# Order of the split-part work in the expert layers, GpSimd making two experts' parts, bias products placed elsewhere

## The diff under test

In the glu layer `rest_of_weights` moves between `hidden` and `low_hidden`; for the last two experts `hidden(i + 1)` moves ahead of `low_hidden(i)`, with the silu in ScalarE's order moved to match. There too, the high part of the weights of expert 2 is made ahead of the exponentials and the table load, `shares()` goes ahead of `low_hidden(0)`, ScalarE makes the gates' high part, and TensorE runs `gate(i + 1)` ahead of `first(i + 2)`. In the plain layer GpSimd makes the low parts of experts 6 and 7, ahead of its addition to the residual in its order, and ScalarE copies the turned gates. In the relu and plain layers the bias products run ahead of the last expert's second product.

```diff
+    LAST = count - ahead - 1
...
+        ASIDE = (6, 7) if kind == "plain" else ()
...
-            def turn_back():
+            def shared_biases():
                 pe.wait_ge(gate_split, 1)
                 for g in range(NG):
                     for m in range(KC):
                         cols = slice(m * P, (m + 1) * P)
-                        pe.matmul(turned_bank(g)[:, cols], b2[0:E, cols], gate_t[:, half(g)], start=True, stop=False)
-                        if m == 0:
-                            pe.wait_ge(summed, NG * (count - 1) + g + 1)
-                        ins = pe.matmul(turned_bank(g)[:, cols], acc[:, g, cols], core.ident[:, :], start=False, stop=True)
+                        pe.matmul(turned_bank(g)[:, cols], b2[0:E, cols], gate_t[:, half(g)], start=(m == 0), stop=False)
+
+            def turn_back():
+                for g in range(NG):
+                    pe.wait_ge(summed, NG * (count - 1) + g + 1)
+                    for m in range(KC):
+                        cols = slice(m * P, (m + 1) * P)
+                        ins = pe.matmul(turned_bank(g)[:, cols], acc[:, g, cols], core.ident[:, :], start=False, stop=(m == KC - 1))
                     ins.then_inc(y_turned, 1)
...
+                elif i in ASIDE:
+                    pe.wait_ge(aside_low, i - ASIDE[0] + 1)
...
+                    if i == count - 1:
+                        shared_biases()
                     token_second(i)
...
             for i in range(count):
+                if i + 1 < count and weighed[i + 1]:
+                    gate(i + 1)
                 if 2 <= i + ahead < count:
                     first(i + ahead)
-                if i + 1 < count and weighed[i + 1]:
-                    gate(i + 1)
                 second(i)
...
+            if kind == "glu":
+                for i in range(EARLY, ahead + 1):
+                    high_weights(act, i, w_high_ready)
             act.wait_ge(step, 4)
             nc.scalar.activation(e_z[:, :, :], centred[:, :, :], ACT.Exp).then_inc(exped, 1)
             if kind == "glu":
                 act.preload_act_table_set("silu_and_others")
                 core.functions = None
-                for i in range(EARLY, ahead + 1):
-                    high_weights(act, i, w_high_ready)
...
-                elif kind == "glu":
-                    act.wait_ge(h_made, (i + 1) * firsts)
-                    after(act, unit_ready, i - 1)
-                    nc.scalar.activation(act_g[i % 2][:, :], h_bank(i, 0), ACT.Silu).then_inc(h_ready, 1)
+                elif kind == "glu" and i <= LAST:
+                    gate_function(i)
...
+                if kind == "plain" and i + ahead + 1 == count - 1:
+                    act.wait_ge(turned, 1)
+                    nc.scalar.copy(gate_t[:, :], gates_turned).then_inc(gate_split, 1)
                 if not by_token:
+                    if LAST <= i < count - 1:
+                        gate_function(i + 1)
+                    if i == 1:
+                        act.wait_ge(taken, 2)
+                        act.wait_ge(turned, 1)
+                        nc.scalar.copy(gate_parts[:, :], gates_turned).then_inc(taken, 1)
                     act.wait_ge(weighed_ready, i + 1)
...
+        if ASIDE:
+            @block.gpsimd
+            def _(pool):
+                for n, i in enumerate(ASIDE):
+                    pool.wait_ge(w_high_ready, i + 1 - EARLY)
+                    low_weights(nc.gpsimd, i, aside_low)
+                pool.wait_ge(aside_low, len(ASIDE))
...
-                if EARLY <= i < count:
+                if EARLY <= i < count and i not in ASIDE:
...
             rest_of_weights(ahead)
             hidden(0)
+            shares()
             low_hidden(0)
             rest_of_weights(ahead + 1)
-            shares()
             hidden(1)
+            rest_of_weights(ahead + 2)
             low_hidden(1)
-            dve.wait_ge(turned, 1)
-            nc.vector.tensor_copy(gate_parts[:, :], gates_turned).then_inc(taken, 1)
             dve.wait_ge(taken, 3)
             low_part(nc, gate_parts[P // 2:, :], gates_turned[P // 2:, :], gate_parts[P // 2:, :]).then_inc(gate_split, 1)
-            rest_of_weights(ahead + 2)
-            for i in range(count):
-                if gated[i]:
-                    hidden(i)
-                    low_hidden(i)
-                    rest_of_weights(i + ahead + 1)
+            for i in range(2, count):
+                if i <= LAST:
+                    hidden(i)
+                rest_of_weights(i + ahead + 1)
+                if LAST < i + 1 < count:
+                    hidden(i + 1)
+                low_hidden(i)
```

More of the change, by code:

```diff
@@ L1824, in experts @@
                   "y_taken", "summed", "y_turned", "unit_made"))
+        aside_low = weighed_ready
         def h_bank(i, m):
@@ L1981, in _, with gate_function @@
                 core.functions = None
-                for i in range(EARLY, ahead + 1):
-                    high_weights(act, i, w_high_ready)
+            def gate_function(i):
+                act.wait_ge(h_made, (i + 1) * firsts)
+                after(act, unit_ready, i - 1)
+                nc.scalar.activation(act_g[i % 2][:, :], h_bank(i, 0), ACT.Silu).then_inc(h_ready, 1)
             for i in range(count):
@@ L2107, in _ @@
                 add_up(0)
-                dve.wait_ge(turned, 1)
-                nc.vector.tensor_copy(gate_t[:, :], gates_turned).then_inc(gate_split, 1)
+                if kind == "relu":
+                    dve.wait_ge(turned, 1)
+                    nc.vector.tensor_copy(gate_t[:, :], gates_turned).then_inc(gate_split, 1)
                 for i in range(1, count):
@@ L2123, in _ @@
                 return
+            assert not gated[0] and not gated[1] and all(gated[2:])
             rest_of_weights(ahead)
             hidden(0)
+            shares()
             low_hidden(0)
             rest_of_weights(ahead + 1)
-            shares()
             hidden(1)
+            rest_of_weights(ahead + 2)
             low_hidden(1)
-            dve.wait_ge(turned, 1)
-            nc.vector.tensor_copy(gate_parts[:, :], gates_turned).then_inc(taken, 1)
             dve.wait_ge(taken, 3)
             low_part(nc, gate_parts[P // 2:, :], gates_turned[P // 2:, :], gate_parts[P // 2:, :]).then_inc(gate_split, 1)
-            rest_of_weights(ahead + 2)
-            for i in range(count):
-                if gated[i]:
+            for i in range(2, count):
+                if i <= LAST:
                     hidden(i)
-                    low_hidden(i)
-                    rest_of_weights(i + ahead + 1)
+                rest_of_weights(i + ahead + 1)
+                if LAST < i + 1 < count:
+                    hidden(i + 1)
+                low_hidden(i)
             dve.wait_ge(y_made, count)
```

## The program it belongs to

```python
# L3_ffn ("glu"), E=16, top 2, F=128; the shared expert of 256 is run as two of 128
shared = jax.nn.silu(xf @ Sg) * (xf @ Su) @ Sd
probs = jax.nn.softmax(xf @ Wr, axis=-1)
topk_p, topk_i = jax.lax.top_k(probs, K)
cw = jnp.zeros((T, n_exp), x.dtype).at[jnp.arange(T)[:, None], topk_i].add(topk_p)
...
    y = jax.nn.silu(xf @ wg) * (xf @ wu) @ wd
    return (acc + y * c[:, None], None)
...
# L1_ffn ("plain"), 8 experts
all_out = jnp.einsum('bsd,edf->bsef', x, We) + bexp
picked = jnp.take_along_axis(all_out, top_idx[..., None], axis=2)
moe_out = jnp.sum(top_vals[..., None] * picked, axis=2)
```

## Where the time went without the edit

| What | Value |
|---|---|
| median of 3 runs | 536.55 us |
| the profiled execution's own time, and the span of its slowest core (core 5) | 534.6 us, 532.8 us |
| spans of the eight cores | 512.6 to 532.8 us |
| TensorE busy, VectorE, ScalarE, GpSimd (shares of the span) | 92%, 54%, 47%, 13% |
| plain layer's experts in core 5's trace | about 309 to 328 us |
| glu layer's experts in core 5's trace | about 478 to 530 us |
| granted TensorE clock of core 5, mean, and in 490 to 524 us | 0.911, 1.00 |
| TensorE in 490 to 524 us (34 us) | 250 matmuls, busy 32.84 us |
| TensorE idle before the gates' transposes (487.01 us) and before a first product at 490.28 us | 0.45 us, 0.56 us |
| GpSimd's low part, 128x512, in the plain layer | 1.27 us (two in 2.54) |
| VectorE's low part of tokens, 128x256: at 309.60 us, and at 310.18 us beside GpSimd's addition (309.80 to 311.14) | 0.40 us, 1.25 us |

### Profiler output for the unedited kernel

The page is one execution under the profiler, slowest core; times in us unless marked ns, Lnnn a source line. Parts: engine busy times, 40 slices in busy tenths (PEclk is TensorE's granted clock), DMA queues, the critical chain, the costliest instruction groups (busy, mean ns, idle before and its releaser), DMA issues. The chain is left out here.

```text
span 532.8 us, 11362 instructions; the slowest of 8 cores (512.6 to 532.8 us)
## 1 busy us (share of the span) xinstructions
PE 491.6 (92%) x4525; PEld 402.7 (76%) x4525; DVE 287.1 (54%) x790; ACT 247.9 (47%) x582; POOL 68.8 (13%) x112
## 2 busy tenths in 40 slices
PE   8799989998999999999968999999898999888996
PEld 6577867777699987888746788667786577567995
DVE  2767751455487665565543696434402423737875
ACT  4767745343278764666364441311432143145552
POOL 3174001000100004500043110000000050020000
PEclk9989999995999998899997888888888788999999
DMA  6950003550692001000077000200335559100000
GB/s 177 328 184 2 2 3 80 172 161 2 171 319 84 1 1 40 2 1 2 3 249 235 14 2 1 59 1 0 116 132 185 173 149 321 66 0 1 2 1 20
DMA packets 9732, 46.15 MB, mean 87 GB/s; under 512 B 3408, under 2 KB 6096, under 8 KB 7248
## 3 DMA queue, kind: packets, MB, share of 16 engines
q1 hardware_dynamic: 8528, 45.30, 27.2%
q10 hardware_dynamic: 1152, 0.13, 0.2%
HBM read 44.90 MB, written 0.26 MB: 85 GB/s over the span
## 5 line engine op out<-in xcount | busy, mean ns | idle before, releaser
L136 PE MATMUL banks<-sb_zero 128*128 128x256 f32 x162 | 50.3, 434 | 3.5 <-POOLq L209 2.2
L427 ACT ACTIVATE sq<-cen 128x256 f32<-128x256 f32 x32 | 13.2, 416 | 78.1 <-DVE cen L468 77.3
L323 PE MATMUL banks<-x_high,w_high 128*128 128x256 f32 x136 | 40.8, 300 | 2.6 <-DVE w_low L1791 1.7
L1787 ACT CAST w_high<-sb_weights 128x768 fp32r<-128x768 f32 (+2 forms) x34 | 27.8, 830 | 24.9 <-DVEq L196 23.6
L323 PE MATMUL banks<-x_low,w_high 128*128 128x256 f32 x136 | 38.4, 282 | 0.0
L136 PEld LDWEIGHTS banks<-sb_zero 128*128 128x128 f32 x162 | 31.0, 214 | 9.7 <-issue 5.9
L323 PE MATMUL banks<-x_high,w_low 128*128 128x256 f32 x136 | 38.3, 282 | 0.0
L1430 ACT ACTIVATE sb_weights<-sb_weights,neg 128x257 f32<-128x257 f32 x64 | 27.5, 500 | 17.8 <-DVE neg L1503 17.8
L323 PEld LDWEIGHTS banks<-x_high,w_high 128*128 128x128 f32 x136 | 25.8, 190 | 5.6 <-issue 5.2
L1791 DVE TENSOR_TENSOR w_low<-sb_weights,w_high 128x768 fp32r<-128x768 f32 (+2 forms) x29 | 27.8, 959 | 3.0 <-ACT w_high L1787 3.0
L1914 PE MATMUL banks<-sb_weights,h 128*128 128x256 f32 x128 | 28.8, 379 | 0.0
(11 more groups left out here) (395 smaller groups left out, 1224.5 us busy)
## 6 DMA issues: line engine op xcount, KB each, us to landing
sb_weights<-in_L_ffn_weights SPq DMA_DIRECT2D x5, 2048.0 KB, 13.5
sb_weights<-in_L_ffn_weights SPq DMA_DIRECT2D x3, 2304.0 KB, 18.8
sb_weights<-in_L_attn_weights SPq DMA_DIRECT2D x1, 2561.0 KB, 17.2
sb_weights<-in_L_xattn_weights SPq DMA_DIRECT2D x1, 2433.0 KB, 12.8
sb_weights<-in_L_xattn_weights SPq DMA_DIRECT2D x1, 2313.0 KB, 21.6
sb_weights<-in_L_xattn_weights SPq DMA_DIRECT2D x1, 2176.0 KB, 13.5
sb_ctx_t<-in_ctx_t SPq DMA_DIRECT2D x1, 2056.0 KB, 14.3
sb_weights<-in_L_attn_weights SPq DMA_DIRECT2D x1, 2056.0 KB, 9.0
```

Source lines behind the costliest of these rows:

```text
L136: pe.matmul(bank, self.zero[:, :].broadcast_to([P, P]), self.zero[:, :].broadcast_to([P, bank.shape[-1]]), start=True, stop=True)
L323: ins = pe.matmul(to, w, x, start=(first and n == 0), stop=(last and n == end))
L427: nc.scalar.activation(sq[:, :, half(h)], cen[:, :, half(h)], ACT.Square).then_inc(squared, 1)
L1787: nc.scalar.copy(w_high[i % PARTS][:, :], whole(order[i])).then_inc(done, 1)
```

## On the chip

Run time went down by 2.4%.

The changed kernel takes 523.83 us (median of 6 runs, 522.93 to 525.48), the kernel before 536.24 us beside it (6 runs, 534.26 to 537.66): a ratio of 0.9763, with a 95% interval of 0.9745 to 0.9781.

What follows compares the result with a forecast made beforehand. VectorE was taken to pace the glu layer before, TensorE's 2.26 us per expert after. Gains of 3.9, 2.1 and 0.8 us sum to 6.8 at most, taken as 6.4: 530.2 us, range 527.8 to 533.3.

Steps and rivals of the forecast that it cites:

- the place of the bias products: Relu and plain layers: the bias products only change places in a TensorE stream with no wait there; nothing counted.
- The glu layer: VectorE's 2.56 us round per expert gives way to TensorE's 2.26 us, by filling VectorE's 0.47 us wait.
- 13 steps: Glu layer's experts: 13 experts by 0.30 us each give 3.9 us.
- The start: Glu layer's start: expert 2's cast goes into ScalarE's wait for the logits, removing a 1.12 us wait and others: 2.1 us.
- the end: Glu layer's end: multiplying the last expert's tile before the previous low part removes most waits like the 0.71 us: 0.8 us.
- The plain layer's other changes: Plain layer: freeing VectorE may give about 0.3 us, but GpSimd's 1.27 us parts can hold it up; nothing counted.
- The way to end slower: Glu clock falls from 1.00 to 0.91, 52 us become 57; plain layer loses about 2 us: 537.5 us; slower, chance 0.05.

## Looking back

### Why the prediction was wrong

The changed kernel takes 523.83 us where the kernel before takes 536.24: 12.4 us less, against a forecast of 6.4. On cores at full clock the gain is 12.9 us and has two causes of about equal size: 6.5 us come from the new order in the glu layer, as forecast, and 6.4 us from the relu and plain layers, nearly all at their ends, where the forecast counted nothing.

**The main cause of what was missed** is the place of the bias products. The prediction said that they only change places in a stream of TensorE that has no wait there, and counted nothing. This step failed. Before, products over 8 rows alternated with products over 128 rows at the end of both layers. That costs twice. Two such instructions step 0.41 us to the next two, where the same alternation with zeros filling all 128 rows steps 0.22. And as they end the granted clock fell from 1.00 to 0.50: on 8 of 8 cores behind the relu layer and on 7 of 8 behind the plain one. The next layer's untouched products then ran at half speed, which took up to 5.65 us in place of 3.04 from its normalization to its first query product; on 7 of 8 cores, and on 1 of 8 after, a later fall cost another 1.4 us. Of the 16 ends (two layers on eight cores) the clock fell on none with the products moved ahead of the last large product, on none with them widened to 128 rows in the old place, and on 3 with them in a row but still last. With the move alone undone in the changed kernel, the time went from 506.2 to about 511.1 us, in executions with every core's mean clock at 0.959 or more: 4.9 us of the change's 13.2 there. The prediction looked for idle time of TensorE only, and there was next to none: what was lost was speed. Why the chip lowers the clock at these products stays open. The alternation alone doesn't settle it, since with the plain layer's other changes in force the same alternating products let the clock fall there on no core.

**The glu layer** was foreseen well. The prediction had VectorE's round of 2.56 us for each expert as the pace before, and TensorE's own 2.26 us as the pace after, by putting the weights' low part into VectorE's wait. Measured are 2.55 and 2.26 us. From one expert's second product to the next, 13 steps took 33.29 us before and 29.48 after: 3.8 us, put at 3.9. The start, put at 2.1 us, gave 2.0, and the end, put at 0.8, gave 0.7. The whole layer gained 6.52 us where the terms summed to 6.8. With the glu changes alone the layer took 49.7 us at full clock, the same as in the whole change.

**The plain layer's other changes** (two experts' low parts on GpSimd, the gates' copy on ScalarE) were counted as nothing, because GpSimd's parts may hold up VectorE. The hold-up is there, in the timelines of VectorE and GpSimd of after (core 7):

```profile
308.61 0.69 DVE L1792 TENSOR_TENSOR w_low<-sb_weights,w_high 128x512 fp32r<-128x512 f32 x1
309.48 1.28 POOL L1792 TENSOR_TENSOR w_low<-sb_weights,w_high 128x512 fp32r<-128x512 f32 x1 [7.26 <-ACT w_high L1788]
310.00 1.30 DVE L1792 TENSOR_TENSOR w_low<-sb_weights,w_high 128x512 fp32r<-128x512 f32 x1
```

VectorE's part takes 1.30 us beside GpSimd in place of 0.69. But TensorE shows no wait among these experts after. This term was mis-sized too. With the bias products in their old places, these changes go with a plain layer shorter by 2.0 us (26.98 in place of 28.98): 0.8 us in its experts, where TensorE's wait of 0.54 us for the adding up is gone, and 1.2 us at its end, where the clock no longer fell. The 1.2 us aren't theirs alone: the bias products in a row, without these changes, brought the layer to 26.95 us. Both together came to 26.22.

**The way to end slower** was a loss of the clock in the denser glu layer, put at 537.5 us; its own terms (530.2, 5 and 2 us) add up to 537.2. It did not come: the layer stayed at 1.00 on all eight cores of after's trace. With the glu changes alone, on another chip, two cores were granted 0.81 in this layer and took 54.35 us where the others took 49.7. So the price in us was about right, but at a lower clock than the 0.91 that was named: scaled as the prediction scales it, 49.7 us at 0.81 would be 61. And such a clock comes without the denser stream too: the kernel before was granted 0.81 on core 5 from about 289 to 422 us.

### What to carry to other kernels

Look at the granted clock behind a stage as well as at the waits in it: a tail of small products can cost more in the next stage than in its own, here 2.6 us against 1.0 at the relu layer. Where products over a few rows alternate with products over all 128, try them in a row ahead of large products, or fill the rows with zeros; here either kept the clock. Where one engine's loop has a single wait, and the next engine's own work is little shorter than the loop, the gain of filling the wait is the difference of the two, and it can be read from the distance of starts: here 2.55 less 2.26 us for each expert.

### What the runs showed of the hardware that was not expected

- The clock can fall while TensorE has no gap. Before the fall on core 2 of before it was busy without a break from 198 to 200 us by the profile; it was at the end of 16 small products, half of them over 8 rows. The two levels, 1.00 and 0.50, are those that the Trainium skill gives for the engine (TensorE: Matmul & The Clock Gate, "What's actually happening": 2.4 and 1.2 GHz), and this trace agrees. The 0.81 of some stretches is a third one in these traces. Why the changed plain layer kept its clock with the alternating products back in place (8 of 8 cores at 1.00) stays open.
- The products over 8 rows are not slow by themselves: eight in a row take 1.15 us, and eight over 128 rows 1.16 (the run with them in a row at the end). The switch is slow. The Trainium skill says that TensorE can load the next weights during a running matmul if the two don't conflict in their row groups, or if the load goes to the background buffer (the same page, "Step-by-step: what each phase is for"). The timelines agree in part: with like rows the next load starts with the running product, with unlike ones 0.20 us behind its start, about the difference between the two steps, 0.41 and 0.22 us. Whether row groups are the reason no run here shows. Core 2 of before, then core 1 with the bias products over 128 rows (PEld is TensorE's weight load):

```profile
197.97 0.27 PE L1885 MATMUL banks<-gate_t,sb_weights 8*128 8x128 f32 x1
198.17 0.19 PEld L1888 LDWEIGHTS banks<-sb_tables,acc 128*128 128x128 f32 x1
...
199.51 0.28 PE L1885 MATMUL banks<-gate_t,sb_weights 128*128 128x128 f32 x1
199.51 0.30 PEld L1888 LDWEIGHTS banks<-sb_tables,acc 128*128 128x128 f32 x2
```
